# A graph network's edge loop: GpSimd pauses twice in each slot of 16 gathers until the gathers issued so far have landed

## The chip, the cores and the metric

One core of a Trainium2 chip runs the whole kernel. The metric is the device time of one execution in microseconds; lower is better. The engines are TensorE (PE, with its weight loads as PEld), VectorE (DVE), ScalarE (ACT), GpSimd (POOL) and SyncE (SP), which only issues DMAs here.

## The reference

A graph with 12,500 nodes (16 features each) and 400,000 edges, sorted by destination, goes through three message-passing layers. An edge makes a 16x16 matrix out of its 8 attributes and applies it to the features of its source node; the messages are summed at the destination node.

```python
def _nnconv(x, src, dst, edge_attr, ew, eb, rw, rb):
    W = (edge_attr @ ew + eb).reshape(edge_attr.shape[0], x.shape[1], rw.shape[1])
    xj = x[src]
    msg = jnp.einsum('ei,eio->eo', xj, W)
    agg = jax.ops.segment_sum(msg, dst, num_segments=x.shape[0])
    return agg + x @ rw + rb
...
for i in range(N_LAYERS - 1):
    h = _nnconv(h, src, dst, edge_attr, edge_w[i], edge_b[i], root_w[i], root_b[i])
    h = _batchnorm(h, bn_gamma[i], bn_beta[i])
    h = jax.nn.relu(h)
h = _nnconv(h, src, dst, edge_attr, edge_w[-1], edge_b[-1], root_w[-1], root_b[-1])
```

Before the layers there is a layer norm, after them a 16x16 prediction and the residual.

## The kernel before

The edges are cut into groups of 3,200 (25 tiles of 128). There are 125 groups in a layer, so 375 in three layers. The program walks through them in bodies of five; a group's place in its body is its slot `u`, and each slot has buffers of its own (`idx`, `ea`, `xg`). In what follows one group's work is called a slot.

The features of the source nodes come in two ways:

- 16 of the 25 tiles (`FETCHED`) are fetched by GpSimd: one indirect DMA (a gather, line L439) for each tile of 128 edges reads 128 rows of 64 bytes from `node_table` in HBM into `xg[u]`. A gather adds 16 to `gathered[u]` when it has landed, one from each of 16 DMA engines.
- 9 tiles (`PICKED`) are made on chip. ACT builds one-hot matrices (L879, L883) from keys that SP loads (L370), PE multiplies them with the node table held in SBUF (L1035), and DVE masks and sums the result (L631, L636).

When both are there, DVE multiplies features with attributes (`multiply`, L586), which needs all 16 gathers of its slot. Then DVE cuts the upper bits off seven tiles (`cut_upper`, L655) and takes the rest (L663), and PE sums the products by destination with one-hot matrices (L988, L991).

Nothing sorts the instructions: each engine has a stream written by hand, and semaphores join them. GpSimd's stream is the function `gather`. At the head of a layer it waits for the new node table (`s_table`). At the head of a slot it waits for the slot's indices (`s_idx`) and for the sums of the group that used the same buffers five groups before (`s_seg`); so it may run up to five slots ahead. Behind these waits stand 16 gathers with nothing between them. At the layer's end stands a branch for edges that are far from their group's first node, which these inputs do not take. GpSimd has no other work in a layer.

SP loads keys, indices and attributes for later slots, held back by credits from ACT and DVE. The tables of the next layer wait for all of a layer's sums.

Of the kernel before, what the change touches and what calls it, by code (L numbers as in the profile page):

```python
# [17 lines left out]
FETCHED = TILES - PICKED  # L18
# [8 lines left out]
HALF = 5  # L27
KEYS = 3
TURNS = 3
WIN = 112  # L30
NODE_P = 125
ROOM = 3
# [7 lines left out]
def gnn_kernel(nc, x, src, dst, edge_attr, edge_w, edge_b, root_w, root_b, gamma, beta, pred_w, pred_b, out):  # L40
# [6 lines left out]
    BODIES = G // SLOTS  # L47
    PER = N // NODE_P
    CHUNKS = PER // SUB
    CN = NODE_P * SUB  # L50
    WINDOWS = -(-N // WIN)
    assert E == G * GE and G == BODIES * SLOTS and FD == P and D * (F + 1) <= 512
# [21 lines left out]
    with ExitStack() as ctx:  # L74
        def sb(name, shape, dt=F32):
            return ctx.enter_context(nc.sbuf_tensor(name, shape, dt))
# [4 lines left out]
        def sem(name):  # L81
            return ctx.enter_context(nc.semaphore(name))
# [5 lines left out]
        xp = [sb(f"xp{i}", [P, TILES, D + FD]) for i in range(PAIR)]  # L88
        hot = [sb(f"hot{i}", [P, TILES, WIN], F32R) for i in range(PAIR)]

# [37 lines left out]

        agg = sb("agg", [D, N + WIN])
        rows = sb("rows", [NODE_P, PER, D])  # L130
# [26 lines left out]

        z = sb("z", [WIN, D + FD])
        z_lower = sb("z_lower", [WIN, D + FD])
        zT = sb("zT", [P, QUAD, WIN])  # L160
        zxT = sb("zxT", [D, QUAD, WIN])
# [33 lines left out]
        p_sel = [bank[3 + i][:, 0:SELW] for i in range(BANKS)]  # L195
        p_t = [bank[i][0:NODE_P, 0:SUB * D].rearrange("p (m d) -> p m d", d=D) for i in range(TURNS)]
        WIDE = TILES * F
# [3 lines left out]
        p_norm = bank[6][0:NODE_P, 0:2 * D]  # L201
        p_r = [bank[i][0:D, 0:CN].rearrange("d (m p) -> d m p", m=SUB) for i in range(TURNS, 2 * TURNS)]

# [25 lines left out]
        s_gath = [sem(f"gathered{u}") for u in range(SLOTS)]  # L229
# [50 lines left out]
        def chunk_of(c):  # L280

            return agg[:, 0:N].rearrange("d (p m) -> d m p", m=PER)[:, bass.ds(c * SUB, SUB), :]
# [19 lines left out]
        def apart(eng):  # L302

            eng.sem_inc(s_mark, 1)  # L304
# [7 lines left out]
        def farthest(eng):  # L312

            eng.wait_ge(s_flag, 1)
            return eng.value_load(far_i[0:1, 0:1], min_val=0, max_val=N)
# [96 lines left out]
        @block.gpsimd  # L412
        def _(pool):
            pool.iota(col_i[:], [[1, P]], base=0, channel_multiplier=0).then_inc(s_iota, 1)
            pool.iota(row_i[:], [[0, 1]], base=0, channel_multiplier=1).then_inc(s_iota, 1)
            for k in range(FOLD):
                pool.iota(low_id_i[:, k:k + 1], [[0, 1]], base=k * P, channel_multiplier=1).then_inc(s_iota, 1)
            def gather_far(layer):
                with pool.Fori(0, G) as g:
                    pool.wait_ge(s_fload, (layer * G + g) * 64 + 64)  # L420
                    apart(pool)
                    for j in range(TILES):
                        pool.indirect_dma_start(
                            out=xp[0][:, j, 0:D], out_offset=None, in_=table[:, :],
                            in_offset=bass.IndirectOffsetOnAxis(ap=far_idx[:, j:j + 1], axis=0),
                        ).then_inc(s_fgath, 16)

            def gather(layer):

                pool.wait_ge(s_table, layer * 16 + 16)  # L430
                apart(pool)
                for b in range(BODIES):
                    for u in range(SLOTS):
                        pool.wait_ge(s_idx[u], (layer * BODIES + b) * 48 + 48)

                        pool.wait_ge(s_seg, layer * G + b * SLOTS + (u + 1))
                        apart(pool)
                        for j in range(FETCHED):
                            pool.indirect_dma_start(  # L439
                                out=xg[u][:, j, :], out_offset=None, in_=table[:, :],  # L440
                                in_offset=bass.IndirectOffsetOnAxis(ap=idx[u][:, j:j + 1], axis=0),
                            ).then_inc(s_gath[u], 16)
                far = farthest(pool)
                with pool.If(far > WIN - 1):
                    gather_far(layer)
                pool.sem_inc(s_mark, 1)

            for layer in range(L):
                gather(layer)
# [3 lines left out]
        def _(dve):  # L453
# [86 lines left out]
            def root_sums(layer):  # L540

                for c, u, n in node_chunks(dve, layer * 2 * CHUNKS):
                    dve.wait_ge(s_root, n + (1 + CREDIT))
                    nc.vector.tensor_scalar(chunk_of(c), p_r[u % TURNS], rb_all[:, bass.ds(layer, 1)], None,
                                            ALU.add).then_inc(s_node, 1)
# [191 lines left out]
            for layer in range(L - 1):  # L737
# [13 lines left out]
                for c, u, n in node_chunks(dve, (layer * 2 + 1) * CHUNKS):  # L751
# [3 lines left out]
                    dve.wait_ge(s_root, n + (1 + CREDIT))  # L755
                    nc.vector.tensor_copy(rows[:, bass.ds(c * SUB, SUB), :], p_t[u % TURNS]).then_inc(s_node, 1)
                dve.wait_ge(s_stats, layer * CHUNKS + CHUNKS)
# [32 lines left out]
            for c, u, n in node_chunks(dve, (2 * L - 1) * CHUNKS):  # L790
                dve.wait_ge(s_root, n + (1 + CREDIT))
                nc.vector.tensor_tensor(rows[:, bass.ds(c * SUB, SUB), :], p_t[u % TURNS],
                                        x_nm[:, bass.ds(c * SUB, SUB), :], ALU.add).then_inc(s_node, 1)
# [6 lines left out]
        def _(act):  # L800
# [10 lines left out]
            for cb in range(CHUNKS // SLOTS):  # L811
# [4 lines left out]
                for u in range(SLOTS):  # L816
                    c = cb * SLOTS + u
                    act.wait_ge(s_chT, cb * SLOTS + (u + 1))
                    nc.scalar.activation(chunk_of(c), p_r[u % TURNS], ACT.Copy).then_inc(s_first, 1)  # L819

# [313 lines left out]
```

## Time and profile before

| what | value |
|---|---|
| median of 3 runs (lowest to highest) | 7962.36 us (7962.15 to 7968.61) |
| the profiled execution: its own time, its span | 7981.32 us, 7979.3 us |
| mean granted TensorE clock in it | 0.970 of full speed |
| busy: PE, DVE, POOL, ACT | 95%, 86%, 74%, 63% of the span |

The profiled execution is 2.0 us longer than its span, and 0.24% longer than the median of the runs. Busy time counts an engine's own instructions; a matmul's end is modelled, so PE's share says more of when it was occupied than of how well. For a gather the profile has the time in which GpSimd prepares it, not the transfer that follows.

### The profile page before, as it was taken

The numbers are of one execution on the slowest core, as the hardware profiler recorded it, in microseconds if no ns is written. First come the engines' busy times: TensorE is split into PE (matmuls) and PEld (weight loads), VectorE is DVE, ScalarE is ACT, GpSimd is POOL, SyncE is SP. The second block draws the span as 40 slices with busy tenths as digits, with TensorE's granted clock in tenths as the row PEclk, the third lists the DMA queues.
The fourth block names the chain that finished last, engine by engine and source line by source line (L and its number), as shares of the span: only waits on it lengthen the run. The fifth ranks groups of instructions, "written<-read, shape, count | busy, mean of one in ns | idle before, by whom it ended". The sixth has DMA issues, their size and how long they took to land.

```text
span 7979.3 us, 122061 instructions
## 1 busy us (share of the span) xinstructions
PE 7599.8 (95%) x44926; PEld 7163.3 (90%) x44926; DVE 6861.3 (86%) x7407; ACT 5047.8 (63%) x8079; POOL 5874.3 (74%) x6010
## 2 busy tenths in 40 slices
PE   6999999999999899999999999989999999999998
PEld 4999999899999699998999999969999999899997
DVE  6999998888888799988888888879998888888885
ACT  5666666666666566666666666656666666666664
POOL 5777777777777577777777777757777777777774
PEclk8999999999999799999999999979999999999998
DMA  4111111111111111111111111111111111111110
GB/s 42 28 28 29 28 29 27 28 28 26 28 28 26 23 30 28 28 28 28 26 28 28 27 27 28 26 24 27 30 28 28 28 28 26 28 28 26 28 26 20
DMA packets 497075, 219.23 MB, mean 27 GB/s; under 512 B 303728, under 2 KB 447728, under 8 KB 496478
## 3 DMA queue, kind: packets, MB, share of 16 engines
q1 hardware_dynamic: 255300, 159.40, 7.9%
q0 software_dynamic: 192000, 49.54, 7.6%
q10 hardware_dynamic: 49178, 2.46, 0.7%
q8 instruction: 358, 5.87, 0.3%
q14 instruction: 239, 1.96, 0.1%
HBM read 207.43 MB, written 3.49 MB: 26 GB/s over the span
## 4 chain that ended last, share of the span: by engine, by line
POOL 61%; issue 19%; PE 18%; DVE 1%; ACT 1%; ACTq 0%; POOLq 0%; DMA 0%; DVEq 0%
POOL xg L439 61%; PE bank L1035 10%; PE bank L991 4%; PE bank L978 1%; PE bank L988 1%; PE bank L1093 1%; PE bank L1105 1%; ACTq L804 0%; PE bank L1007 0%; PE bank L1008 0%; ACT agg L819 0%; POOLq L304 0%; ACTq L805 0%; DVE xp L586 0%; PE bank L1001 0%
## 5 line engine op out<-in xcount | busy, mean ns | idle before, releaser
L439 POOL DMA_INDIRECT xg<-node_table,idx x6000 | 5873.4, 979 | 2025.2 <-issue 1875.4
L1035 PE MATMUL bank<-nodes,low_hot 128*128 128x400 f32 x27000 | 5162.1, 349 | 78.2 <-DVE spread L631 59.2
L1035 PEld LDWEIGHTS bank<-nodes,low_hot 128*128 128x128 f32 x27000 | 4933.5, 190 | 226.9 <-DVE spread L631 129.1
L879 ACT ACTIVATE distance<-key,low_id 128x640 bf16<-128x640 int16 (+1 forms) x3000 | 2076.1, 763 | 108.9 <-ACT low_hot L883 72.9
L883 ACT ACTIVATE low_hot<-distance,one 128x640 fp32r<-128x640 bf16 (+1 forms) x3000 | 2072.1, 763 | 0.0
L631 DVE TENSOR_TENSOR spread<-mask,bank 128x400 f32<-128x400 uint8 x3375 | 1720.7, 566 | 209.8 <-PE bank L1035 209.5
L991 PE MATMUL bank<-xp,hot 128*112 128x144 f32 x13500 | 1719.1, 286 | 0.0
L586 DVE TENSOR_TENSOR xp<-xg,bank 128x3200 f32<-128x3200 f32 x375 | 1306.9, 3485 | 469.8 <-DMA xg<-node_table,idx 467.9
L991 PEld LDWEIGHTS bank<-xp,hot 128*112 128x112 f32 x13500 | 1682.0, 177 | 0.0
L843 ACT ACTIVATE xparts<-cut_room 128x1008 fp32r<-128x1008 f32 x375 | 393.6, 1050 | 1848.1 <-DVE cut_room L655 1848.1
L636 DVE TENSOR_REDUCE xg<-spread 128x80 f32<-128x2000 f32 x750 | 1521.0, 2028 | 25.6
L579 DVE TENSOR_TENSOR hot<-bank,dst_rel 128x2800 fp32r<-128x2800 f32 x375 | 1150.4, 3068 | 0.0
L847 ACT ACTIVATE zT<-bank 128x112 f32<-128x112 f32 x375 | 99.1, 264 | 735.8 <-PE bank L1002 729.2
L988 PE MATMUL bank<-xparts,hot 128*112 128x288 f32 x2625 | 506.7, 310 | 0.0
L663 DVE TENSOR_TENSOR xparts<-xp,cut_room 128x1008 fp32r<-128x1008 f32 x375 | 453.2, 1209 | 12.9
L988 PEld LDWEIGHTS bank<-xparts,hot 128*112 128x112 f32 x2625 | 396.9, 176 | 7.4 <-issue 4.4
L1001 PE MATMUL bank<-ident,z 112*128 112x112 f32 x375 | 107.4, 286 | 190.5 <-DVE z L670 188.8
L1001 PEld LDWEIGHTS bank<-ident,z 112*128 112x128 f32 x375 | 52.1, 139 | 246.4 <-DVE z L670 246.2
L655 DVE TENSOR_SCALAR cut_room<-xp 128x1008 int32<-128x1008 int32 x375 | 259.0, 691 | 0.0
L679 DVE TENSOR_TENSOR agg<-agg,bank 16x112 f32 x375 | 96.1, 256 | 141.9 <-DVE agg L679 128.2
L894 ACT ACTIVATE xp<-xg 128x400 f32<-128x400 f32 x375 | 199.1, 531 | 8.1 <-DMA xg<-node_table,idx 6.9
L670 DVE TENSOR_TENSOR z<-z_lower,bank 112x144 f32<-112x144 f32 x375 | 112.4, 300 | 94.0 <-ACT z_lower L838 94.0
(104 smaller groups left out, 1573.6 us busy)
## 6 DMA issues: line engine op xcount, KB each, us to landing
key<-edge_keys SPq DMA_DIRECT2D x375, 288.0 KB
xg<-node_table,idx POOLq DMA_INDIRECT x6000
ea<-in_edge_attr SPq DMA_DIRECT2D x375, 64.0 KB
ea<-in_edge_attr SPq DMA_DIRECT2D x375, 36.0 KB
idx<-in_src SPq DMA_DIRECT2D x375, 8.0 KB
node_table<-rows SPq DMA_DIRECT2D x3, 781.2 KB
xp<-node_table SPq DMA_DIRECT2D x9, 192.0 KB
xp<-in_x SPq DMA_DIRECT2D x2, 781.2 KB
```

What stands on the lines that cost most here:

```text
L439: pool.indirect_dma_start(out=xg[u][:, j, :], out_offset=None, in_=table[:, :], in_offset=bass.IndirectOffsetOnAxis(ap=idx[u][:, j:j + 1], ...
L579: return nc.vector.tensor_tensor(buf[:], p_col.unsqueeze(1).to_broadcast([P, TILES, WIN]), rel.unsqueeze(2).to_broadcast([P, TILES, WIN]), ...
L586: return nc.vector.tensor_tensor(buf[:, :, D:D + FD].rearrange("p j (f d) -> p j f d", d=D), xj, ef, ALU.mult)
L631: nc.vector.tensor_tensor(spread[:, t - t0, :, :], mask[k % PAIR][:, t, :].unsqueeze(1).to_broadcast([P, D, FINE]), p_sel[t % BANKS].rearr ...
L636: nc.vector.tensor_reduce(xg[u % SLOTS][:, FETCHED + t0:FETCHED + t1, :], spread[:, 0:t1 - t0, :, :], AX_X, ALU.add).then_inc(s_xg, 1)
L663: nc.vector.tensor_tensor(xparts[:, :, 1, :], xp[k % PAIR][:, 0:CUT, :], xcut, ALU.subtract).then_inc(s_lower, 1)
L843: nc.scalar.activation(xparts[:, :, 0, :], xcut, ACT.Copy).then_inc(s_upper, 1)
L879: nc.scalar.activation(distance[f][:, 0:tiles.stop - tiles.start, :], key[u % KEYS][:, tiles, :], ACT.Abs, bias=low_id[:, f:f + 1]).then_i ...
L883: nc.scalar.activation(low_hot[:, f, tiles, :], distance[f][:, 0:tiles.stop - tiles.start, :], ACT.Relu, bias=one[:], scale=-1.0).then_inc ...
L988: last = nc.tensor.matmul(p_parts, onehots[:, j, :], xparts[:, j, :, :].rearrange("p a b -> p (a b)"), **ends)
L991: nc.tensor.matmul(p_z, onehots[:, j, :].bitcast(F32), products[:, j, :], **ends)
L1035: last = nc.tensor.matmul(p_sel[t % BANKS], low_hot[:, f, t, :], nodes[i][:, f, :, :].rearrange("p d f -> p (d f)"), start=(f, i) == (0, 1 ...
```

## The change

Ahead of the fifth and of the thirteenth gather of each slot (`j` of 4 and of 12) GpSimd waits for `gathered[u]` to reach the count of all gathers issued into this buffer so far: the earlier bodies' and the `j` of this slot. There are two such waits in a slot, 750 in the program. Number, order, sources and targets of the gathers stay as they were, and the other engines' streams are not touched.

```diff
 TURNS = 3
+RESTS = (4, 12)
 WIN = 112
...
                         pool.wait_ge(s_seg, layer * G + b * SLOTS + (u + 1))
                         apart(pool)
                         for j in range(FETCHED):
+                            if j in RESTS:
+                                pool.wait_ge(s_gath[u], (layer * BODIES + b) * (16 * FETCHED) + 16 * j)
                             pool.indirect_dma_start(
                                 out=xg[u][:, j, :], out_offset=None, in_=table[:, :],
                                 in_offset=bass.IndirectOffsetOnAxis(ap=idx[u][:, j:j + 1], axis=0),
```

## Rows read from the trace of the kernel before

**Rows 1.** The page: busy time, chain that ended last by engine and line, GpSimd's group

```profile
PE 7599.8 (95%) x44926; PEld 7163.3 (90%) x44926; DVE 6861.3 (86%) x7407; ACT 5047.8 (63%) x8079; POOL 5874.3 (74%) x6010
...
POOL 61%; issue 19%; PE 18%; DVE 1%; ACT 1%; ACTq 0%; POOLq 0%; DMA 0%; DVEq 0%
...
L439 POOL DMA_INDIRECT xg<-node_table,idx x6000 | 5873.4, 979 | 2025.2 <-issue 1875.4
```

**Rows 2.** Waits of GpSimd: line, releaser, us in total, times, longest us

```profile
POOL xg L439 <- issue: 1875.4, 5994, 48.2
POOL xg L439 <- DMA node_table<-rows: 127.7, 2, 63.9
POOL xg L439 <- DMA ea<-in_edge_attr: 21.5, 2, 21.2
POOL xg L439 <- PE bank L988: 0.6, 2, 0.3
```

**Rows 3.** Windows: us, busy time and instructions by engine, clock, DMA share, GB/s

```profile
200.00:1200.00 1000.00, 999.51 (x6126) 966.38 (x6126) 922.50 (x987) 672.85 (x1092) 758.52 (x793) 1.00 0.16 29
1300.00:2600.00 1300.00, 1240.12 (x7424) 1181.37 (x7422) 1118.21 (x1195) 815.41 (x1323) 992.98 (x1008) 0.99 0.15 27
...
2697.50:5266.20 2568.70, 2477.46 (x14739) 2345.57 (x14738) 2242.60 (x2389) 1636.30 (x2635) 1959.16 (x2000) 0.98 0.16 27
```

**Rows 4.** DVE's waits for gathers in 200 to 1200 us, then 1300 to 2600

```profile
DVE xp L586 <- DMA xg<-node_table,idx: 1.4, 1, 1.4
...
DVE xp L586 <- DMA xg<-node_table,idx: 120.1, 59, 3.0
```

**Rows 5.** The multiply L586 in 2900 to 3110 us: duration ns, first and last start

```profile
L586 DVE TENSOR_TENSOR xp<-xg,bank x11: 3475/3478/3489, 2908.6 to 3102.1; 128x3200 f32<-128x3200 f32 x11
```

**Rows 6.** Timeline at 4000 us: start, us, instruction, [idle before it <-releaser]

```profile
4003.32 0.94 POOL L439 DMA_INDIRECT xg<-node_table,idx  x1 [0.30 <-issue]
4004.57 0.95 POOL L439 DMA_INDIRECT xg<-node_table,idx  x1 [0.30 <-issue]
4005.82 0.95 POOL L439 DMA_INDIRECT xg<-node_table,idx  x1 [0.30 <-issue]
4006.99 3.49 DVE L586 TENSOR_TENSOR xp<-xg,bank 128x3200 f32<-128x3200 f32 x1 [1.49 <-DMA xg<-node_table,idx]
4015.82 0.98 POOL L439 DMA_INDIRECT xg<-node_table,idx  x1 [0.30 <-issue]
4016.01 0.68 DVE L655 TENSOR_SCALAR cut_room<-xp 128x1008 int32<-128x1008 int32 x1
4017.11 1.64 POOL L439 DMA_INDIRECT xg<-node_table,idx  x1 [0.30 <-issue]
4019.05 0.94 POOL L439 DMA_INDIRECT xg<-node_table,idx  x1 [0.30 <-issue]
```

**Rows 7.** The chain that ended last, second layer's start: start us, us, what

```profile
2688.95 7.69 DMA node_table<-rows
2696.64 0.02 issue
2696.67 0.02 POOLq L304
2696.68 0.08 issue
2696.76 0.04 POOLq L304
2696.80 0.73 issue
2697.54 0.95 POOL xg L439
```

**Rows 8.** Timeline at 179 us, the first layer's sixth slot

```profile
178.82 0.95 POOL L439 DMA_INDIRECT xg<-node_table,idx  x1 [21.20 <-DMA ea<-in_edge_attr]
```

**Rows 9.** Timeline at 4582 us, a multiply that started later than most

```profile
4581.47 0.94 POOL L439 DMA_INDIRECT xg<-node_table,idx  x1 [0.30 <-issue]
...
4584.65 3.49 DVE L586 TENSOR_TENSOR xp<-xg,bank 128x3200 f32<-128x3200 f32 x1 [2.25 <-DMA xg<-node_table,idx]
```

**Rows 10.** GpSimd's gathers: all (duration ns min/median/max), then in Rows 4's stretches

```profile
L439 POOL DMA_INDIRECT xg<-node_table,idx x6000: 942/947/4126, 49.6 to 7899.2; - x194
...
L439 POOL DMA_INDIRECT xg<-node_table,idx x793 | 759.8, 958 | 241.8 <-issue 241.2 <-DMA ea<-in_edge_attr 0.3 <-PE bank L988 0.3
...
L439 POOL DMA_INDIRECT xg<-node_table,idx x1008 | 993.7, 986 | 307.3 <-issue 307.3
```

**Rows 11.** Timeline at 1405 us: two long gathers, one behind the other

```profile
1405.26 1.24 POOL L439 DMA_INDIRECT xg<-node_table,idx  x1 [0.30 <-issue]
1406.80 1.64 POOL L439 DMA_INDIRECT xg<-node_table,idx  x1 [0.30 <-issue]
```

## The prediction

> **What bounds the kernel now.** I read the page first. By busy time PE leads with 95% and GpSimd has 74% [rows 1], which would make PE the bound. The chain that ended last says otherwise: 61% of it is GpSimd's gathers and 19% is "issue", the 0.30 us between one gather and the next; PE has 18% [rows 1]. GpSimd's waits settle it. Of 6000 gathers 5994 waited for nothing but that gap; the rest are the two layer starts, one hole of 21.2 us, and trifles [rows 2]. So from a layer's table to its last gather GpSimd never stands still: in the second layer 2000 gathers fill 2568.7 us [rows 3], which is 2568.7/125 = 20.55 us a slot. A gather and its gap take 0.95 + 0.30 = 1.25 us, 16 of them 20.0 us, and some long gathers add the rest.
>
> PE and DVE need less. Where they do not wait for gathers, ten slots pass in 3102.1 - 2908.6 = 193.5 us [rows 5], 19.35 a slot. At a layer's start GpSimd is ahead, and PE is occupied in 999.5 of 1000 us with one wait for gathers; from about 1300 us its lead is used up, and the multiply waits for gathers in 59 of some 63 slots [rows 3, 4]. Either way the layer ends when GpSimd's 2000th gather has landed and that last slot is worked off. **What lengthens GpSimd's slot lengthens the layer by as much**, in the early slots too, since GpSimd loses a lead there that it never regains.
>
> **The change, part by part.** Nothing is removed, and the instructions of other engines stay. Added are 750 waits. Behind each waiting gather stand the slot's remaining gathers and all later slots on GpSimd; the multiply waits for them, and PE behind that. No other engine's work hides it.
>
> *Does the wait find its count reached?* A slot's last gather was prepared at 4004.57 + 0.95 = 4005.52; the multiply, idle for 1.49 us by then, was let go by the landing and started at 4006.99, 1.47 us behind [rows 6]. A start comes 0.02 us behind its release [rows 7], so the landing is 1.45 us behind the end. The next gather would start 0.30 us behind it. Every wait is therefore a true one.
>
> The Trainium skill, page "DMA: Bandwidth & Descriptors", section "Anatomy of one DMA — SWDGE (gpsimd) path", gives some 2.0 us fixed for a DMA from GpSimd, most of it spent on confirming that the write arrived. Counted from the gather's start, 2.02 us would land 1.07 us behind its end, an estimate from that page; the sum below would be 750 x (1.07 + 0.75 - 0.30) = 1140 us instead of 1425. The row's 0.95 + 1.45 = 2.40 us decides.
>
> *How soon does GpSimd start again?* The trace has no gather that waits on another gather. The nearest row is the layer start: the table landed at 2696.64, the gather started at 2697.54, 0.90 us later [rows 7]. Of that, 0.14 us are two semaphore instructions and the step between them, and 0.02 us is the reaction to the landing; 0.73 us lie between the last of them and the gather. Lower bound: 0.02 us, if all of the 0.73 us can be done while waiting. Upper bound: 0.90 us. I take 0.02 + 0.73 = 0.75 us, the row of the same instruction started from rest.
>
> *One wait.* 1.45 + 0.75 = 2.20 us between two gathers where 0.30 stood: 1.90 us more. 750 x 1.90 = **1425 us**.
>
> *The hole in the first layer.* At 178.82 us GpSimd had stood 21.20 us for attributes [rows 8]; that load is freed by the first slot's multiply, which does not depend on late gathers. GpSimd arrives there five slots, ten waits, 19.0 us later, so the hole covers **-19 us**. The later layers have no such hole [rows 2].
>
> *Long gathers.* DVE's L655 ran from 4016.01 to 4016.69 beside a gather of 0.98 us, and the next took 1.64 us [rows 6]. All gathers together take 5873.4 us [rows 1], 191 more than 6000 at the median of 947 ns [rows 10]. Where GpSimd paces, the mean is 986 ns and the excess 16 x 39 = 0.62 us a slot; earlier it is 958 and 0.18 [rows 10]. L655 starts 9.0 us behind the multiply, so 10.5 us behind the end of the slot before. With one pause of 2.20 us behind it the seventh gather then runs from 9.7 to 10.7 us and the eighth from 11.0: L655 meets running gathers again, not a pause. I count **0**. Bounds: -191 us if every meeting fell into a pause; and if each slot paid the 0.29 + 0.69 = 0.98 us of the pair at 1405 us [rows 11], 375 x 0.98 - 191 = +177 us.
>
> The Trainium skill, page "SBUF — State Buffer", section "Who interferes with whom", says that a DVE tensor_scalar in its 2-port mode and GpSimd fully block one another. Rows 6 agree: L655 is a tensor_scalar, and the gather after it is 0.69 us longer than the median, about L655's own 0.68. By that rule the pauses could swallow such blocks, worth no more than the 191 us above.
>
> *Landing on a busier queue.* At 4584.65 a multiply was let go 4584.65 - 4582.41 = 2.24 us behind its last gather's end [rows 9], 0.77 us later than the usual. If one wait of each slot met that, 375 x 0.77 = +289 us. I take the usual 1.45 us for both waits, as most rows have it.
>
> *Sum.* 1425 - 19 = 1406 us on the profiled execution's 7981.3 us: 9387. The runs' median lies 19 us below that execution, so I forecast **9368 us**, a ratio of 1.177. A slot of GpSimd becomes 20.55 + 3.80 = 24.35 us, and DVE and PE wait about 24.35 - 19.35 = 5.0 us in nearly all slots.
>
> **The rivals.**
>
> *A quick restart.* If the next gather is made ready during the wait, the gap is 1.45 + 0.02 = 1.47 us, 1.17 more than now: 878 - 12 = 866 us, 8828 us in the median. With the usual 0.30 us from one gather to the next as the restart, it is 750 x 1.45 - 15 = 1073 us, 9035. For it: gathers now follow one another at 0.30 us. Against it: the layer start's 0.73 us, which stands behind instructions already done.
>
> *Busier queues*, as above: 9368 + 289 = 9657 us.
>
> *TensorE's clock.* PE's pauses of 5 us a slot could bring its granted clock down from full speed, 2.4 GHz, to 1.2 GHz. Now it is 1.00 where PE is always busy and 0.99 where it waits for gathers [rows 3], so it does fall there, but rarely. PE's slot is 19.35/(1 - s/2) us at a share s of half clock; it passes 24.35 us, and decides, from s = 0.41. At s = 0.6 it is 27.6 us, 375 x 3.3 = 1240 us more than the forecast, some 10600 us. Against it: a PE that falls behind no longer pauses.
>
> *PE hides the waits: the other side.* If PE paced the kernel, as its 95% suggests, GpSimd's waits would fall into its slack, and the time would stay at 7962 us. It decides if PE's own slot is 24.35 us or more. Rows 5 have 19.35 and rows 2 no wait of GpSimd for PE beyond 0.6 us, so almost nothing speaks for it. A gain has one source, the 191 us of long gathers, and even the quick restart's 866 us is more than that.
>
> **How the numbers follow.** The forecast's mechanism with a restart from rest: 0.64. Quick restart, 8830 to 9040: 0.20. Busier queues, about 9660: 0.08. The clock: 0.05. PE hides it: 0.03. The forecast's own range is 9190 to 9560, from 9368 with -178 and +177 for the long gathers and +0.15 us a wait at most at the restart, cut to what is likely together. The whole range reaches to the quick restart's end at 8820 and to the busier queues at 9660. All bounds together would be 8637 to 9950. A measurement of this kernel can tell about 0.2% from no change. Slower by over 0.2%: 0.97, from all cases but the last; within 0.2%: 0.02; faster: 0.01, the last case with some of the 191 us.
>
> **What would show it.** Right: two gathers in each slot with some 2.2 us idle ahead of them, put down to the gather's landing, and 14 with 0.30; about 1650 us of such waits; GpSimd's slot near 24.3 us; the multiply waiting in nearly all slots; GpSimd's median gather still 947 ns; the chain still GpSimd's. A gap of 1.5 us would show the quick restart; 2.2 at one wait and 3.0 at the other the busier queues; half clock over long stretches with PE always busy the clock; and GpSimd waiting for PE (`s_seg`) that PE paces. The prediction is wrong if a gather's landing or restart differs from these rows by more than 0.3 us, since each 0.1 us is 75 us of time.

## The result and the profile after

The changed kernel takes 9018.97 us (median of 4 runs, 9012.98 to 9025.88) against 7962.25 us: a ratio of 1.133 [1.131, 1.135]. It is slower, as forecast, and inside the whole range of 8820 to 9660 us, but 349 us below the number and 171 us below the forecast's own range. The profiled execution took 9025.9 us, 1044.6 us more than that of before, with a span of 9023.1 us.

The page after, the lines that answer to [rows 1] (busy time, the chain that ended last by engine and by line, GpSimd's group):

```profile
PE 7960.3 (88%) x44926; PEld 7438.8 (82%) x44926; DVE 6865.2 (76%) x7407; ACT 5063.7 (56%) x8079; POOL 5877.3 (65%) x6010
...
POOL 60%; issue 25%; DMA 10%; PE 3%; DVE 1%; ACT 0%; ACTq 0%; POOLq 0%; DVEq 0%; SPq 0%
POOL xg L442 60%; DMA xg<-node_table,idx 10%; PE bank L1038 1%; PE bank L1096 1%; PE bank L1108 0%; PE bank L981 0%; PE bank L994 0%; ACTq L807 0%; ACT agg L822 0%; POOLq L305 0%; DMA node_table<-rows 0%; DVE xp L589 0%; ACTq L808 0%; PE bank L991 0%; PE bank L952 0%
...
L442 POOL DMA_INDIRECT xg<-node_table,idx x6000 | 5876.5, 979 | 3065.5 <-issue 1647.1
```

GpSimd worked as long as before, 5877 against 5874 us. Its idle time grew, and the chain has a new member, "DMA xg" with 10%: gathers, from their start to their landing, on which GpSimd's next gather waited. GpSimd's waits after, as [rows 2]:

```profile
POOL xg L442 <- issue: 1647.1, 5247, 48.1
POOL xg L442 <- DMA xg<-node_table,idx: 1280.1, 747, 4.5
POOL xg L442 <- DMA node_table<-rows: 128.4, 2, 64.4
POOL xg L442 <- PE bank L991: 5.9, 3, 2.1
POOL xg L442 <- DMA ea<-in_edge_attr: 3.9, 1, 3.9
```

747 of the 750 waits stand in the second row, 1280.1/747 = 1.714 us each, in place of the usual gap of 0.30. The other three are the row put down to PE, 5.9 us together: each stands ahead of a thirteenth gather, so they too are waits of the change. The hole of 21.2 us in the first layer has shrunk to 3.9. So the time is accounted for: 750 x (1.714 - 0.305) = 1057 us, less 17 for the hole, is 1040 of the 1044.6 us. A slot of GpSimd in the second layer grew from 20.55 to 23.3 us.

One wait in the chain (start us, us, what):

```profile
4007.07 0.94 POOL xg L442
4008.01 0.30 issue
4008.32 2.27 DMA xg<-node_table,idx
4010.59 0.26 issue
4010.85 0.94 POOL xg L442
```

The gather issued at 4008.32 was prepared by 4009.26 and landed at 4010.59, and the next one started 0.26 us behind the landing. The same 0.26 us stand behind the landing in nearly all of the 750 waits. At the layer's start of before 0.90 us lay there [rows 7].

DVE waits for gathers far more, as the window from 1300 to 2600 us shows, to be read against the second line of [rows 4] (120.1 us); the busy times by window answer to [rows 3]:

```profile
DVE xp L589 <- DMA xg<-node_table,idx: 220.7, 55, 6.2
...
200.00:1200.00 1000.00, 911.05 (x5313) 868.89 (x5312) 801.06 (x855) 584.22 (x946) 663.48 (x683) 0.96 0.14 25
1300.00:2600.00 1300.00, 1155.10 (x6575) 1093.70 (x6574) 991.72 (x1060) 722.96 (x1171) 876.58 (x896) 0.94 0.14 24
```

PE's granted clock falls from 0.99 to 0.94 where GpSimd paces, so it is more often at 1.2 instead of 2.4 GHz, but no wait of GpSimd for PE remains once the three above are counted with the change.

### The profile page after: what moved, and what is told of

It reads as the page before. It is cut to its first block, busy times and chain, and to the rows that moved or that the text cites. A ratio compares the mean times of both kernels' runs of the same rounds, so it can differ in the third digit from the quotient of the medians.

```text
span 9023.1 us, 122061 instructions
## 1 busy us (share of the span) xinstructions
PE 7960.3 (88%) x44926; PEld 7438.8 (82%) x44926; DVE 6865.2 (76%) x7407; ACT 5063.7 (56%) x8079; POOL 5877.3 (65%) x6010
## 4 chain that ended last, share of the span: by engine, by line
POOL 60%; issue 25%; DMA 10%; PE 3%; DVE 1%; ACT 0%; ACTq 0%; POOLq 0%; DVEq 0%; SPq 0%
POOL xg L442 60%; DMA xg<-node_table,idx 10%; PE bank L1038 1%; PE bank L1096 1%; PE bank L1108 0%; PE bank L981 0%; PE bank L994 0%; ACTq L807 0%; ACT agg L822 0%; POOLq L305 0%; DMA node_table<-rows 0%; DVE xp L589 0%; ACTq L808 0%; PE bank L991 0%; PE bank L952 0%
## 5 line engine op out<-in xcount | busy, mean ns | idle before, releaser
L442 POOL DMA_INDIRECT xg<-node_table,idx x6000 | 5876.5, 979 | 3065.5 <-issue 1647.1
L1038 PE MATMUL bank<-nodes,low_hot 128*128 128x400 f32 x27000 | 5453.9, 362 | 109.4 <-DVE spread L634 81.3
L1038 PEld LDWEIGHTS bank<-nodes,low_hot 128*128 128x128 f32 x27000 | 5214.8, 200 | 296.7 <-DVE spread L634 195.3
L1004 PE MATMUL bank<-ident,z 112*128 112x112 f32 x375 | 127.0, 339 | 842.9 <-DVE z L673 842.4
L666 DVE TENSOR_TENSOR xparts<-xp,cut_room 128x1008 fp32r<-128x1008 f32 x375 | 453.1, 1208 | 12.9
L658 DVE TENSOR_SCALAR cut_room<-xp 128x1008 int32<-128x1008 int32 x375 | 262.9, 701 | 0.0
L841 ACT ACTIVATE z_lower<-bank 112x144 f32<-112x144 f32 x375 | 109.0, 291 | 95.5 <-PE bank L991 52.5
```

The source lines that it names most:

```text
L442: pool.indirect_dma_start(out=xg[u][:, j, :], out_offset=None, in_=table[:, :], in_offset=bass.IndirectOffsetOnAxis(ap=idx[u][:, j:j + 1], ...
L666: nc.vector.tensor_tensor(xparts[:, :, 1, :], xp[k % PAIR][:, 0:CUT, :], xcut, ALU.subtract).then_inc(s_lower, 1)
L1038: last = nc.tensor.matmul(p_sel[t % BANKS], low_hot[:, f, t, :], nodes[i][:, f, :, :].rearrange("p d f -> p (d f)"), start=(f, i) == (0, 1 ...
```

## The experiments

Each kernel is compared with the kernel before on its own chip. The names of the theories are those of the expectations.

**Where the wait sits.** The change, with a semaphore increment that nobody waits for between the wait and its gather:

```diff
                                 pool.wait_ge(s_gath[u], (layer * BODIES + b) * (16 * FETCHED) + 16 * j)
+                                apart(pool)
                             pool.indirect_dma_start(
```

> The change with a semaphore instruction (an increment nobody waits for) between each new wait and its gather. Theory A (where the wait sits decides the restart): in the changed kernel the wait is carried by the gather itself and the gather starts 0.26 us after the landing; with an instruction between, the start falls back to what stood at the layer start of before, 0.02 + 0.04 + 0.73 us, so a gap of about 2.24 us instead of 1.71 and 750 x 1.94 - 19 = 1436 us over before: about 9400 us. Rival B (the layer start was slow because GpSimd had rested for 64 us): the instruction adds only its own 0.06 us, 750 x 0.06 = 45 us over the changed kernel: about 9065 us.

Measured: 9398.69 us, 1.181 [1.179, 1.183]. Its waits, and one of them in the chain:

```profile
POOL xg L443 <- DMA xg<-node_table,idx: 1680.2, 744, 4.9
...
4002.94 0.94 POOL xg L443
4003.89 0.31 issue
4004.20 2.38 DMA xg<-node_table,idx
4006.58 0.02 issue
4006.61 0.02 POOLq L305
4006.62 0.73 issue
4007.36 0.94 POOL xg L443
```

The gap is 1680.2/744 = 2.26 us, and the 0.73 us of the layer's start [rows 7] are back behind the semaphore instruction, after a rest of 2 us instead of 64. Theory A holds, B falls: it is not the length of the rest. That the time agrees with the expected 9400 us to 1 us is in part luck, since the gathers together took 5839.6 us here, 34 less than in before. With the wait on the gather itself the same landing is followed by a start in 0.26 us. One line of code costs 380 us. It costs this only behind a wait that had to wait: at each slot's head such an increment stands in both kernels, and where its waits have long been met, a slot's first gather follows at the usual 0.30 us, as the one at 4005.82 does [rows 6]. That the gather stands ready on the engine's side while it waits fits this; what it has done by then the trace does not show.

**A wait that finds its count reached.** The same places, but the wait is for the slot before, whose gathers have long landed:

```diff
-                            if j in RESTS:
-                                pool.wait_ge(s_gath[u], (layer * BODIES + b) * (16 * FETCHED) + 16 * j)
+                            if j in RESTS and layer + b + u:
+                                pool.wait_ge(s_gath[u - 1], (layer * BODIES + b + (u > 0)) * (16 * FETCHED))
```

> The same two waits a slot, but for the gathers of the slot before, which landed some 3.8 us earlier by then, so that every wait finds its count reached. Theory A (only the landing that is still to come costs): the time of before within 0.2%, gaps of 0.30 us everywhere. Rival E (a wait on the instruction costs by itself, since the gather can't be made ready ahead): at least 0.1 us a wait, 75 us and more, 8037 us or above.

Measured: 7959.31 us, 1.0002 [0.9992, 1.0012]. GpSimd's first row of waits is that of before:

```profile
POOL xg L442 <- issue: 1875.1, 5996, 48.3
```

The wait as an instruction is free; theory A holds, E falls. What costs is the part of a transfer that the wait lets come to an end while nothing is prepared.

**One wait, ahead of the fifth gather** (`RESTS = (4,)`).

> Only the wait ahead of the fifth gather. Theory A (each wait costs GpSimd its landing plus restart, and GpSimd paces everywhere): 375 x 1.41 = 529, less 7 in the first layer's hole: about 8485 us, half of the change's loss. Rival C (part of the loss comes from somewhere else, such as PE at half clock after its longer pauses): less or more than half; if PE's pauses only begin to cost beyond some length, the first wait is cheaper, about 8350 us or below.

Measured: 8541.72 us, 1.073 [1.071, 1.075], so 582 us more than before, not 522. The waits of this kernel, then three of them and the key loads (SP, L371) ahead of each:

```profile
POOL xg L442 <- DMA xg<-node_table,idx: 717.8, 375, 4.4
...
3993.01 0.33 SPq L371 DMA_DIRECT2D key<-edge_keys  x1
3997.86 0.94 POOL L442 DMA_INDIRECT xg<-node_table,idx  x1 [2.48 <-DMA xg<-node_table,idx]
4014.70 0.33 SPq L371 DMA_DIRECT2D key<-edge_keys  x1
4019.95 0.94 POOL L442 DMA_INDIRECT xg<-node_table,idx  x1 [1.63 <-DMA xg<-node_table,idx]
4036.64 0.33 SPq L371 DMA_DIRECT2D key<-edge_keys  x1
4041.97 0.94 POOL L442 DMA_INDIRECT xg<-node_table,idx  x1 [1.70 <-DMA xg<-node_table,idx]
```

Theory A's mechanism holds, its size does not: a wait is 717.8/375 = 1.91 us here. Where SP issued a key load 2.4 us before the wait began (3993.01 against 3997.86 - 2.48 = 3995.38), the gather landed late and the wait took 2.48 us; where the load was 3.6 us old, 1.63 and 1.70 us. Counted over the whole trace, the waits with a key load under 2.5 us old are 130 of 375, and 2.34 us long in the mean; those with one older than 3.5 us are 244, and 1.69 us. SP issues three smaller loads (indices and attributes) behind each key load, mostly within 1.5 us, so the trace does not tell which of the four delays the landing, and no run moved them by themselves. This is the forecast's rival of the busier queues. In the change only 29 of the waits ahead of the fifth gather meet a key load under 2.5 us old. Theory C is not needed: (1.91 - 0.305) x 375 - 8 = 594 us, less 27 us because the gathers took 5846.7 us, covers the 568 us between the profiled spans.

**One wait, ahead of the ninth gather** (`RESTS = (8,)`).

> One wait a slot, ahead of the ninth gather instead of the fifth. Theory A with the long gathers blamed on DVE's cut of the upper bits: that instruction starts 10.5 us behind the end of the slot before, and the pause lies from 10.0 to 11.7 us, so it falls into the pause, the long gathers vanish (0.62 us a slot where GpSimd paces) and the time is about 8485 - 190 = 8295 us, with a mean gather near 0.95 us. Rival D (the long gathers have another cause, or the block only moves to another gather): the same as one wait ahead of the fifth, about 8485 us.

Measured: 8503.03 us, 1.068 [1.067, 1.070]; waits of 639.3/375 = 1.70 us, gathers of 977 ns in the mean. The timeline of it, from the cut (L658) on:

```profile
4017.66 0.94 POOL L442 DMA_INDIRECT xg<-node_table,idx  x1 [0.30 <-issue]
4019.11 0.67 DVE L658 TENSOR_SCALAR cut_room<-xp 128x1008 int32<-128x1008 int32 x1
4019.82 1.21 DVE L666 TENSOR_TENSOR xparts<-xp,cut_room 128x1008 fp32r<-128x1008 f32 x1
4020.24 1.61 POOL L442 DMA_INDIRECT xg<-node_table,idx  x1 [1.64 <-DMA xg<-node_table,idx]
```

The cut ran wholly inside the pause, from 4019.11 to 4019.78, and the gather that began 0.46 us later was long all the same: D's forecast of the time came (here D is any cause but the cut), and the blame on the cut fell for this gather. From here on "theory D" is the opposite, the blame on the cut, as the expectations below have it. What does run when the long gather begins is the subtraction, L666 here and L663 in before: it ended at 4021.03, 0.79 us behind the gather's start, and the gather took 0.67 us over 0.94. A new theory, F: a gather that begins while this instruction runs takes longer by what is left of it, less 0.12 us; in short, it is held until 0.12 us before the end. The trace of before bears this out beyond one row: 213 gathers began with 0.71 to 0.82 us of the subtraction left, and each took longer by that time less some 0.12 us; 158 began with less than 0.14 us left, and none was held. It is the one DVE instruction of the loop with both inputs in SBUF, and the gather reads its indices from SBUF; which of the gather's accesses is held no run shows. The Trainium skill, page "SBUF — State Buffer", section "Who interferes with whom", has both rules, one for a tensor_scalar in its 2-port mode and one for two SBUF inputs against a GpSimd instruction that reads SBUF, and the prediction had picked the first; it also tells of a probe in which a tensor_tensor stalled no DMA, where the 0.67 us here are a gather that a tensor_tensor did hold.

**The subtraction with one input in PSUM**, on before; it is replaced by a multiplication by zero, which leaves the lower parts of seven tiles out:

```diff
-                nc.vector.tensor_tensor(xparts[:, :, 1, :], xp[k % PAIR][:, 0:CUT, :], xcut,
-                                        ALU.subtract).then_inc(s_lower, 1)
+                nc.vector.tensor_tensor(xparts[:, :, 1, :], xp[k % PAIR][:, 0:CUT, :],
+                                        p_col[:, 0:1].unsqueeze(1).to_broadcast([P, CUT, D + FD]),
+                                        ALU.mult).then_inc(s_lower, 1)
```

> The kernel before, with the subtraction behind the cut (L663) replaced by a multiplication of the same shape whose second input is a column of zeros in PSUM: the lower parts of seven tiles are left out of the sums. The cut stays as it is. Theory F: only this instruction took both inputs from SBUF, so the long gathers vanish, mean near 0.947 us, and 5873 - 6000 x 0.947 = 191 us are gained: about 7770 us. Theory D: no change, 7960 us.

Measured: 7812.13 us, 0.981 [0.980, 0.983]. The gathers' group, and one gather that began inside the replaced instruction:

```profile
L439 POOL DMA_INDIRECT xg<-node_table,idx x6000 | 5706.2, 951 | 2025.2 <-issue 1872.3
...
4004.45 1.21 DVE L663 TENSOR_TENSOR xparts<-xp,bank 128x1008 fp32r<-128x1008 f32 x1
4004.84 0.95 POOL L439 DMA_INDIRECT xg<-node_table,idx  x1 [0.30 <-issue]
```

167 of the 191 us are gone from the gathers and 151 from the time, with the cut untouched. The gather at 4004.84 had 0.82 us of the instruction ahead of it and was not held, nor was any other of the 223 in this trace that began with more than 0.6 us of it left. F holds; D falls as the main cause. 40 us of F's 191 stayed: 24 of them in the gathers, some 14 of these in gathers that began inside the cut.

**The same replacement in the changed kernel** (lower parts left out).

> The same replacement (lower parts left out) in the changed kernel. Theory F: its gathers too are 979 ns in the mean, so the pauses swallowed none of the blocks, and the replacement gains as much as before, 6000 x (0.979 - 0.945) = 204 us: about 8815 us. Theory D: no change, 9019 us.

Measured: 8895.76 us, 1.117 [1.115, 1.119] to before, 123 us below the change. The gathers lose 5876.5 - 5721.6 = 155 us, and the waits grow by 27:

```profile
L442 POOL DMA_INDIRECT xg<-node_table,idx x6000 | 5721.6, 954 | 3092.2 <-issue 1647.3
...
POOL xg L442 <- DMA xg<-node_table,idx: 1306.7, 746, 4.5
```

Theory F again; in the change, too, the pauses swallowed hardly any of the blocks.

**The cut as a second instruction with two SBUF inputs**, on before:

```diff
-                nc.vector.tensor_scalar(xcut.bitcast(I32), xp[k % PAIR][:, 0:CUT, :].bitcast(I32), -(1 << 12), None,
-                                        ALU.bitwise_and).then_inc(s_cut, 1)
+                nc.vector.tensor_tensor(xcut.bitcast(I32), xp[k % PAIR][:, 0:CUT, :].bitcast(I32),
+                                        upper_bits[:].unsqueeze(1).to_broadcast([P, CUT, D + FD]),
+                                        ALU.bitwise_and).then_inc(s_cut, 1)
```

> The kernel before, with DVE's cut of the upper bits (L655) as a tensor_tensor with a broadcast mask, so that it takes two inputs from SBUF and has no two-port form. In one wait ahead of the ninth gather the cut ended 0.46 us before the next gather began, and that gather was 0.67 us long all the same, so the cut may not be the cause. Theory F (long gathers come from DVE instructions with both inputs in SBUF, here the subtraction behind the cut, L663): a second such instruction of about 1.2 us stands directly ahead of it, long gathers become longer or more, mean over 1.01 us, 8100 us or above. Theory D (they come from the cut's two-port form): they vanish, mean near 0.95 us, about 7775 us.

Measured: 7934.44 us, 0.997 [0.996, 0.998], gathers of 971 ns: neither forecast. Its timeline:

```profile
4018.10 1.20 DVE L657 TENSOR_TENSOR cut_room<-xp,upper_bits 128x1008 int32<-128x1008 int32 x1
4019.05 1.06 POOL L440 DMA_INDIRECT xg<-node_table,idx  x1 [0.30 <-issue]
4019.33 1.21 DVE L666 TENSOR_TENSOR xparts<-xp,cut_room 128x1008 fp32r<-128x1008 f32 x1
4020.42 0.94 POOL L440 DMA_INDIRECT xg<-node_table,idx  x1 [0.30 <-issue]
```

F's number was wrong because it forgot the phase. A block needs a gather that begins inside the instruction. Here one began 0.25 us before the cut's end and was held 1.06 - 0.94 = 0.12 us; the next began 0.12 us before the subtraction's end and was not held. The longer cut had moved the subtraction half a microsecond against the gathers. The whole trace shows the same at a larger scale: 364 gathers began inside the new cut and took 148 us more together, 359 began in the last 0.13 us of the subtraction behind it and took none. A gather let go 0.12 us before the cut's end is followed by the next 0.94 + 0.30 us later, when the subtraction is almost over, which leaves nothing to hold. D is wrong here too: this cut has two SBUF inputs and holds gathers by F's rule.

**A full version with the cut in PSUM.** Six of seven cut tiles go to PSUM banks 0 and 1, and ACT copies them behind the subtraction instead of beside it. The cut also waits for ACT's copy of the group before (`s_zT`), which cost DVE 3.8 us in all. The main lines:

```diff
+                for tiles, cut in xcuts:
+                    last = nc.vector.tensor_tensor(xparts[:, tiles, 1, :], xp[k % PAIR][:, tiles, :], cut,
+                                                   ALU.subtract)
+                last.then_inc(s_lower, 1)
...
-                act.wait_ge(s_cut, k + 1)
+                act.wait_ge(s_lower, k + 1)
```

> A version of before that computes all of the reference: the cut upper bits of six of the seven tiles go to two PSUM banks that are free at that moment, so that the subtraction reads one input from PSUM for six tiles and only the seventh (about 0.2 us) takes both from SBUF; ACT copies the cut after the subtraction instead of beside it. DVE has four more short instructions a slot, about 0.5 us. Theory F: mean gather near 0.95 us, GpSimd's slot 20.1 us, about 7800 us. Rival G: DVE's and ACT's longer chain makes PE's and DVE's slot longer than GpSimd's 20.0 us, and nothing or less than 0.5% is gained.

Measured: 8251.43 us, 1.037 [1.035, 1.038]. The gathers fell to 947 ns, with a subtraction and no multiplication this time, and the time rose: rival G. Its chain by engine, in which GpSimd has no share left, and three of its longer waits:

```profile
ACT 40%; PE 25%; DVE 22%; issue 10%; DVEq 2%; ACTq 1%
...
ACT xparts L852 <- DVE xparts L670: 2642.7, 375, 8.2
...
DVE z L678 <- ACT z_lower L846: 613.2, 282, 5.7
...
POOL xg L442 <- DMA ea<-in_edge_attr: 322.6, 251, 23.7
```

As far as these waits tell, ACT's later copy pushes its next key comparison and its copy of the sums back, DVE waits for that (613.2 us, where before has 94.0), and GpSimd for a load that DVE frees: a loop through ACT and DVE is now longer than GpSimd's slot. No run takes this loop apart.

**The subtraction in pieces**, on before, all of the reference computed; first two, then four (`((0, 2), (2, 4), (4, 6), (6, 7))`):

```diff
-                nc.vector.tensor_tensor(xparts[:, :, 1, :], xp[k % PAIR][:, 0:CUT, :], xcut,
-                                        ALU.subtract).then_inc(s_lower, 1)
+                for a, z in ((0, 4), (4, 7)):
+                    last = nc.vector.tensor_tensor(xparts[:, a:z, 1, :], xp[k % PAIR][:, a:z, :], xcut[:, a:z, :],
+                                                   ALU.subtract)
+                last.then_inc(s_lower, 1)
```

> The kernel before, with the subtraction behind the cut (L663) in two instructions (four and three tiles), the same arithmetic. Theory F with its size: a gather that begins while the subtraction runs is held until its end, less some 0.12 us. If GpSimd gets in between two instructions, a gather is held by what is left of one half (0.7 us and less) instead of 1.2: about half of the 190 us comes back, some 7870 us, mean gather near 0.96 us. Rival H: back-to-back DVE instructions leave no opening; the block is as long as before or longer by the second instruction's start-up, 7960 us or a little more.

> The same subtraction in four instructions (two, two, two tiles and one). Theory F: a gather is held by at most 0.3 us less 0.12, nearly nothing; about 150 us come back, some 7810 us like the kernel whose subtraction read PSUM, unless DVE's some 0.4 us more a slot make its own slot longer than GpSimd's 20.1 us. Rival H: no opening, 7960 us or more.

Measured: 7905.24 us, 0.992 [0.991, 0.993], in two pieces; 7847.73 us, 0.985 [0.983, 0.986], in four. The gathers' groups in that order:

```profile
L439 POOL DMA_INDIRECT xg<-node_table,idx x6000 | 5800.7, 967 | 2025.6 <-issue 1876.0
```

```profile
L439 POOL DMA_INDIRECT xg<-node_table,idx x6000 | 5745.6, 958 | 2026.8 <-issue 1876.3
...
4007.11 0.68 DVE L655 TENSOR_SCALAR cut_room<-xp 128x1008 int32<-128x1008 int32 x1
4007.39 1.22 POOL L439 DMA_INDIRECT xg<-node_table,idx  x1 [0.30 <-issue]
4007.82 1.43 DVE L664 TENSOR_TENSOR xparts<-xp,cut_room 128x288 fp32r<-128x288 f32 x4
4008.91 0.94 POOL L439 DMA_INDIRECT xg<-node_table,idx  x1 [0.30 <-issue]
```

F holds, H falls: GpSimd gets in between two pieces. The gathers gave back 73 and 128 us, the time 65 and 122, less than expected (some 90 and 150). In two pieces all 371 gathers that began among them were held, each until some 0.12 us before the end of its own piece. In four pieces the gather that began at 4008.91, inside the pieces, took its 0.94 us. It began in the last 0.12 us of the third piece. Of the 371 gathers that began among the pieces in that trace, 319 met such an end of a piece and were not held; the other 52 were held, by at most 0.30 us. So a part of the gain over two pieces is phase. The one at 4007.39 began inside the cut, 0.40 us before its end, and was held 0.28 us: so the cut holds gathers by the same rule, when one begins in it. This version is faster than the kernel before and the changed one.

## Why the prediction was right, and what was off

*The bound.* Right: GpSimd's stream paces all three layers, and what was added to it arrived at the end, 1040 of 1044.6 us.

*Every wait is a true one, landing 1.45 us behind the end of preparation.* Right: all 750 had to wait, and 1.71 - 0.26 = 1.45 us is the mean of 747 of them. The 2.0 us of the Trainium skill's page "DMA: Bandwidth & Descriptors", section "Anatomy of one DMA — SWDGE (gpsimd) path", would be short for a gather here: from its start to its landing it took 2.27 us in the chain's row.

*The restart.* This is the term that was mis-sized: 0.75 us forecast, 0.26 measured, 750 x 0.49 = 368 us, against a miss of 349. The row of the layer start [rows 7] was read as the price of starting a gather from rest. It is the price of starting one behind a semaphore instruction, as the kernel with such an instruction showed by landing on 9399 us, near the forecast's 9368. Rows 6 held a hint: the same increment stands ahead of each slot's first gather, and the gap there is 0.30 us. What came is the rival of the quick restart, close to its second form of 0.30 us and 9035 us; the rival had been given 0.20. By the prediction's own sign of being wrong, a restart off by more than 0.3 us, this step failed, and the time lies in the whole range only because that range reached to this rival.

*The hole.* -17 us instead of -19. The ten waits ahead of it added 17.9 us, and not 10 x 1.41, because the first two, at the layer's start, took 4.1 and 3.6 us.

*Long gathers.* The sum's 0 was right, 5876.5 against 5873.4 us, but it was argued from the wrong instruction, so in part this is luck. The place was later than argued: the prediction had the cut meet the seventh gather and the eighth, and of the 463 gathers over 1.0 us in the changed kernel 421 are the eighth to the tenth of their slot. The cause was wrong in the main: in before, the gathers that began in the subtraction account for 143 of the 191 us, those that began in the cut for 26. Rows 6 spoke against the cut from the start: it ended at 4016.69, the long gather began 0.42 us later, and that its excess of 0.69 us is as long as the cut's 0.68 was a coincidence. The forecast's own range took -178 us for this term where the text works out -191; nothing rests on the difference.

*Busier queues.* The price was real, though rare in the change: 1.91 us a wait with one wait at the fifth gather, 1.70 at the ninth. Which load sets it is open.

*The clock and PE.* The clock fell as that rival says, to 0.94 in the windows above, and did not decide: GpSimd had 60% of the chain that ended last and PE 3%. PE did not hide the waits.

## What to carry to other kernels

A wait on an engine that prepares transfers costs what the transfer still needs after its preparation, plus a restart less the usual gap, and it costs that on the path if this engine paces. A wait whose count is already reached is free, so ask of each wait how old the thing is that it waits for. The restart depends on whether the wait rides on the transfer's own instruction, so look what stands between a wait and its work before a price is taken from another place in the trace. When a GpSimd instruction is now and then longer, look which DVE instruction runs as it begins; here cutting that one into four pieces gained 122 us, where giving it an input from PSUM at the price of a later copy lost 288.

## What the runs showed of the hardware that was not expected

- A gather that waits by itself starts 0.26 us behind the landing; with one semaphore instruction between it is 0.02 + 0.02 + 0.73 us. Back to back the gap is 0.30 us, also across a semaphore instruction whose wait has long been met.
- A gather that begins while DVE combines two SBUF tiles is held until that instruction's end less 0.12 us: 0.79 us left of the subtraction gave 0.67 us of delay, 0.25 left of the cut with two inputs gave 0.12. With one input from PSUM none of 223 gathers was held. In four pieces, 1.43 us together, the longest hold was 0.30 us.
- A landing is slower beside fresh loads: 2.48 us of waiting with a key load 2.4 us old and three smaller loads behind it, 1.63 with a key load 3.6 us old.
